# Attention in a fused transformer layer: both value products of a block issued in one run

### What is the reference?

```
x = x + layernorm(attn(layernorm(x)))        # this change acts inside attn
x = x + layernorm(ffn(layernorm(x)))

# attn: b=4, t=1024, e=256, h=16 heads of s=16
xd = (x @ W_down).reshape(b, t, h, s)
keys, queries, values = per-head s x s projections of xd
attn = softmax(queries . keys)               # 1024 x 1024 for each of 64 heads
out = (attn . values).reshape(b, t, e) @ W_unify + b_unify
```

### What was edited?

Within a block, the order on TensorE was score units 0, 1, 2, products of bank 0, score unit 3, products of bank 1. It becomes score units 0, 1, 2, products of bank 0, products of bank 1, score unit 3. No instruction is added or removed, and the waits that each instruction has are the same.

```diff
                     scores(n, JH * m + 1, first)
                     scores(n, JH * m + 2, first)
                     if behind:
-                        products(*behind, 0, first)
+                        for c in range(CHUNKS):
+                            products(*behind, c, first)
                     scores(n, JH * m + 3, first)
-                    if behind:
-                        products(*behind, 1, first)
```

### What did one profiled run look like?

The page is one execution under the profiler, slowest core; times in us unless marked ns, Lnnn a source line. Parts: engine busy times, 40 slices in busy tenths (PEclk is TensorE's granted clock), DMA queues, the critical chain, the costliest instruction groups (busy, mean ns, idle before and its releaser), DMA issues.

```text
span 929.1 us, 12820 instructions
## 1 busy us (share of the span) xinstructions
PE 822.8 (89%) x4254; PEld 306.3 (33%) x4254; DVE 468.1 (50%) x898; ACT 626.3 (67%) x751; POOL 101.1 (11%) x120
## 2 busy tenths in 40 slices
PE   4866979999999999999999999998469999989880
PEld 2433522222222222222222222223325665537260
DVE  7956940452254044314522541342783879785854
ACT  2433459999999999999999999995245335171311
POOL 5312210000000000000000000000110113121213
PEclk9978999999999999999999999999779999999995
DMA  4599340553255235414532552300000000000011
GB/s 149 177 179 198 135 138 13 58 70 44 26 69 69 28 41 69 59 26 52 69 46 22 69 69 32 37 0 1 0 0 1 1 1 36 11 23 24 0 46 46
DMA packets 43895, 49.52 MB, mean 53 GB/s; under 512 B 9317, under 2 KB 31278, under 8 KB 43862
## 3 DMA queue, kind: packets, MB, share of 16 engines
q1 hardware_dynamic: 37218, 46.89, 29.5%
q10 hardware_dynamic: 6644, 2.23, 1.1%
HBM read 31.93 MB, written 17.17 MB: 53 GB/s over the span
## 4 chain that ended last, share of the span: by engine, by line
PE 73%; DVE 12%; issue 6%; ACT 3%; POOL 2%; ACTq 2%; DMA 1%; SPq 1%; POOLq 0%; DVEq 0%
PE psum L1239 27%; PE psum L1224 26%; PE psum L1349 5%; PE psum L1324 4%; PE psum L1277 2%; PE psum L1162 2%; PE psum L1298 2%; PE psum L1150 2%; DVE region L961 2%; DMA qk_parts<-comb 1%; ACT region L576 1%; DVE ln_y_stats L709 1%; POOL ln_v_rstd L394 1%; DVE region L1021 1%; DVE shift_v L1032 1%
## 5 line engine op out<-in xcount | busy, mean ns | idle before, releaser
L576 ACT ACTIVATE region<-psum 128x1024 f32<-128x1024 f32 x512 | 483.5, 1030 | 30.9 <-PE psum L1224 30.9
L1224 PE MATMUL psum<-region 99*128 99x512 bf16 x1024 | 268.3, 384 | 8.2 <-ACT region L576 5.8
L1239 PE MATMUL psum<-region 128*32 128x512 f32 x2048 | 272.7, 605 | 0.1
L864 DVE COPY region<-psum 128x512 f32<-128x512 f32 x32 | 22.1, 691 | 341.8 <-PE psum L1239 341.5
L1224 PEld LDWEIGHTS psum<-region 99*128 99x128 bf16 x1024 | 78.8, 98 | 285.1 <-ACT region L576 216.8
L869 DVE RECIPROCAL region<-region 128x1024 f32<-128x1024 f32 (+1 forms) x19 | 105.3, 5541 | 0.7
L1324 PE MATMUL psum<-region,w 128*128 128x512 f32 (+1 forms) x160 | 80.2, 625 | 9.5 <-DVE vall L990 9.3
L1239 PEld LDWEIGHTS psum<-region 128*32 128x32 f32 x2048 | 40.4, 108 | 109.4 <-issue 107.9
L1349 PE MATMUL psum<-w,vall 128*128 128x256 f32 (+1 forms) x320 | 71.8, 382 | 0.0
L1349 PEld LDWEIGHTS psum<-w,vall 128*128 128x128 f32 (+1 forms) x320 | 59.9, 190 | 11.2 <-issue 3.3
L646 ACT CAST region<-psum 128x512 bf16<-128x512 f32 (+1 forms) x40 | 22.9, 584 | 59.2 <-PE psum L1337 55.2
(11 more groups left out here) (132 smaller groups left out, 638.7 us busy)
## 6 DMA issues: line engine op xcount, KB each, us to landing
region<-qk_parts SPq DMA_DIRECT2D x192, 128.0 KB
qk_parts<-comb SPq DMA_DIRECT2D x48, 256.0 KB, 3.1
xall<-in_L_attn_x SPq DMA_DIRECT2D x8, 512.0 KB, 3.5
out<-region SPq DMA_DIRECT2D x8, 512.0 KB, 2.9
w<-in_L_ffn_W ACTq DMA_DIRECT2D x2, 288.0 KB
w<-in_L_ffn_W ACTq DMA_DIRECT2D x1, 512.0 KB
shift_parts<-zeros SPq DMA_DIRECT2D x1, 384.0 KB, 2.3
region<-shift_parts SPq DMA_DIRECT2D x14, 24.0 KB
```

What stands on the lines that cost most here:

```text
L576: act.activation(probs[:, s % PROBS, :], bank(2 * SLOT[s], 2), ACT.Exp, scale=SCALE).then_inc(exp_done, 1)
L864: dve.tensor_copy(num[:, cols], bank(6 + c))
L1224: ins = pe.matmul(bank(2 * SLOT[s] + c), krows[g][0:ROWS, j, kt * P:(kt + 1) * P], qrows[g][0:ROWS, j, c * CHUNK:(c + 1) * CHUNK], start=T ...
L1239: ins = pe.matmul(bank(6 + c)[j * 32:(j + 1) * 32, :], vst[g][:, kt, j, :], probs[:, (m * JH + j) % PROBS, c * CHUNK:(c + 1) * CHUNK], sta ...
```

### What were the times without the change?

| what | value |
|---|---|
| device time, median of 3 runs | 929.86 us (927.41 to 933.7) |
| span of the profiled execution | 929.1 us |
| TensorE matmul busy | 822.8 us (89%) |
| ScalarE busy | 626.3 us (67%) |
| VectorE busy | 468.1 us (50%) |
| GpSimd busy | 101.1 us (11%) |
| TensorE clock, slices of the attention stage | 9 (90% or more of full speed) |
| chain that ended last: TensorE | 73%, of it products 27% and scores 26% |

### Faster or slower?

Run time went up by 2.4%.

The changed kernel takes 952.12 us (951.72 to 954.91, 4 runs) beside 928.93 us before (a median of four runs; the first three gave 929.86 us): a ratio of 1.024, 95% interval 1.021 to 1.0269. It is slower by 23 us. The profiled execution has a span of 950.4 us. In it the attention stage, from the start of the first score matmul to that of the last value product, is 536.7 us long (128.5 to 665.2 us); before it was 511.5 us (129.1 to 640.6 us). So the loss lies in this stage: it is 25.2 us longer in these two executions. The rest of them is 3.9 us shorter after the change, and no run here shows why.

The account below looks back on a forecast made before the run. TensorE was taken to bound the kernel before, at 3.92 us a block; afterwards a three-slot circle of 4.18 us was expected to, 0.26 us more in 127 blocks, 33 us, giving 962 us, range 938 to 982.

Parts of the forecast that it names:

- TensorE bounds a block before the change: In the chain of waits, a block is TensorE's runs laid end to end, 3.92 us; ScalarE is close behind with 3.77 us.
- one change between scores and products: One alternation fewer per block on TensorE, claimed to save 0.11 to 0.22 us if it were all that counted.
- a circle through one exponential: From unit 2 through products, unit 3 and its exponential to the next unit 2: 4.18 to 4.29 us, low end expected.
- the product run: Both banks' value products between units 2 and 3, put at 0.99 + 0.88 to 0.99 us, so 1.87 to 1.98 us.
- the restart of unit 2 after the exponential: Time until unit 2 starts with freshly loaded weights after unit 3's exponential, estimated at 0.1 us.
- the start of the exponential: Delay from the end of unit 3's record to its exponential on ScalarE, put at about 0.04 us.
- The two units: Score units 2 and 3 around the products in the circle, put at 0.54 us and 0.60 us.
- the products' waits for the readers of the accumulators: Value products waiting for accumulator readers; claimed not to change the sum, as a whole block still lies between.
- the rival in which the kernel gets faster: TensorE stays ahead, ScalarE's 3.77 us sets the block, 0.15 us less in 127 blocks, 911 us; over 1% faster: 0.1.

### Why was the prediction right, and what was mis-sized?

The main cause of the 23 us: with both product runs placed end to end, a block of attention (four score units, 0 to 3, and 16 value products) is set by a closed circle of waits instead of by TensorE's work. A score unit may start only when the exponential of three units back has ended, because there are three score slots. In the changed kernel each unit 2 therefore waits for a sequence that begins with the unit 2 of the block before: unit 2 (0.60 us), 16 products (1.85 us), unit 3 (0.55 us), its exponential (1.03 us), with hand-overs of 0.02 and 0.05 us. These rounded pieces add up to 4.10 us, and from start to start a block measured 4.11 us beside 3.93 us before: 0.18 us in 127 blocks, 23 us. With a fourth score slot, whose bank came free by letting all products share one accumulator bank, the same order of instructions took 3.69 us a block and 897.41 us in all, ratio 0.9635 (0.9592 to 0.9679) to the kernel before; the same fourth slot in the old order took 924.73 us.

The steps of the prediction, one by one:

- It said that TensorE bounds a block before the change, at 3.92 us, with ScalarE close behind. This held: with a fourth slot the old order kept its 3.93 us, so no wait for a slot lay in it.
- It said that merging takes one change between scores and products out of a block, worth 0.11 to 0.22 us to TensorE. The saving was real, and a little larger: 3.93 us with two runs and 3.69 us with one, both with four slots, so 0.24 us at least, as ScalarE is full at 3.69 us too. The old order paid it in two places: two score matmuls in a run of their own took 0.54 us instead of 2 x 0.215 us, and the second product run 0.99 us instead of the 0.86 us by which it lengthens a run (1.85 - 0.99). The Trainium skill says in TensorEngine Tiling (Array Packing), Key Properties, that a change of the tiling mode drains TensorE. The trace agrees as far as it goes: the scores use all 128 columns of the array, the products strips of 32, and one alternation less in a block saved at least 0.24 us; that the drain is what costs this time is not shown by a run.
- It said that the three slots turn the merged run into a circle through one exponential, and that this outweighs the saving. This was the deciding step, and it held. The chain after has the pieces that were named, in that order, and both engines stand still where that was forecast: TensorE 0.25 us before unit 2, ScalarE 0.34 us before the exponential of unit 3. When the exponentials were cut to three quarters of their columns in 7 of the 8 pairs, 0.21 us shorter each, the block there fell by 0.21 us, from 4.11 to 3.90 us, and the kernel to 926.93 us: one exponential a block lies in the circle, not four and not none. When the run of products was moved behind unit 3, the block stayed at 4.11 us and the kernel took 948.68 us; it is the length between two neighbouring units that counts, not where in the block it stands.
- The terms of that circle that were mis-sized: the product run was put at 1.87 to 1.98 us and took 1.85 us; the restart of unit 2 after the exponential was put at 0.1 us, from no row, and took 0.05 us; the start of the exponential was put at 0.04 us and took 0.02 us. The two units were put at 0.54 and 0.60 us and took 0.60 and 0.55 us, which cancels but for 0.01 us. In all 4.18 us were forecast and 4.11 us measured. Beside the 3.92 us forecast and the 3.93 us measured for a block before, that is 0.26 and 0.18 us a block, or 33 and 23 us in 127 blocks, the 10 us between 962 and 952 us.
- It said that the products' waits for the readers of the accumulators do not count. This held: the matmuls of the products waited only 1.1 us in all, and for an exponential; the block in which an accumulator is read out and used again (430.38 to 434.49 us) took 4.11 us like the others.
- For the rival in which the kernel gets faster, it took ScalarE's floor to be 3.77 us, the length of four exponentials in its timeline. That was too high: the figure holds the tail of the last one, which overlaps the next. In the kernel with four slots ScalarE ran without a gap at 3.69 us for four, 0.92 us from start to start, and 1.03 us is only what one takes alone. With 3.69 us as the floor, that rival's sum would have come to about 900 us.

Why the old order escaped the circle can be read from the same pieces. With one bank's products between unit 2 and unit 3, the circle is by estimate 0.54 + 0.99 + 0.60 + 0.02 + 1.03 + 0.05 = 3.23 us, below TensorE's 3.93 us: 0.7 us to spare. The second bank's products lengthen the circle by 0.86 us, and the spare time is gone.

The Trainium skill says in Perfetto Trace Analysis, Optimization Strategy, that one gap which keeps returning on an engine that should be full can mean too little SBUF or PSUM for the next tile. The trace agrees: TensorE's 0.25 us before unit 2 returned in each block, and a fourth PSUM slot removed it.

### What carries over to other kernels?

Where two engines hand buffers round, add up the circle that the number of buffers closes (work in front, the longest run between, work behind, the other engine's latency alone, the hand-overs) and compare it with each engine's own work in that time. A longer uninterrupted run saves switching, here 0.24 us of 3.93 us, but what is put end to end lengthens the circle, here by 0.86 us; here it paid only once a further buffer took up that length. In a circle an instruction counts with its latency (1.03 us here), in a throughput with its start-to-start time (0.92 us).

### What did the runs show of the hardware?

- An exponential of 128 x 1024 from PSUM took 1.03 us by its own record and 0.92 us from start to start in a row of them; one of 128 x 768 took 0.82 us by its own record.
- From the end of an exponential's record to the start of the waiting score matmul were 0.05 us, from the end of a score matmul's record to the exponential 0.02 us. The forecast had 0.1 us and 0.04 us for them.
- An alternation of score matmuls (128 columns wide) and value products (strips of 32 columns) cost TensorE at least 0.24 us, though neither busy time nor idle time shows a gap there: the pipelined records cover it, and only the distance from start to start tells.
